# A four-layer attention kernel without its eight products of ones at the start of TensorE's program

### Which function is being tuned?

```python
def _mha(x, kv, Wq, Wk, Wv, mask, causal):
    m = mask[:, None]
    Q = jnp.einsum('bsd,hdk->bhsk', x, Wq) * m
    K = jnp.einsum('bsd,hdk->bhsk', kv, Wk) * m
    V = jnp.einsum('bsd,hdk->bhsk', kv, Wv) * m
    energy = jnp.einsum('bhsk,bhtk->bhst', Q, K)
    lengths = jnp.sum(energy[:, :, 0, :] != 0, axis=-1)
    ...
    score = jax.nn.softmax(energy / jnp.sqrt(jnp.asarray(dk, energy.dtype)), axis=-1)
    out = jnp.einsum('bhst,bhtk->bhsk', score, V) * m
...
mask0 = 1.0 - jnp.all(x == 0, axis=2, keepdims=True).astype(x.dtype)
z = _mha(x, x, Wq1, Wk1, Wv1, mask0, causal=True)
x1 = _layernorm(x + z, ln1_g, ln1_b)
```

### Which lines change?

The two counts of products of ones become zero. The eight products are gone, in both places; the wait of TensorE for the tile of ones stays, and so does the tile, which later steps use as well. No load, no other step and no order changes.

```diff
-WARM_UP = (5, 3)
+WARM_UP = (0, 0)
```

### Where does the old version spend its time?

How to read it: one execution, slowest core, us unless ns; L and a number is a source line. 1 busy time by engine, 2 the same in 40 slices (tenths; PEclk the granted TensorE clock), 3 DMA queues, 4 the chain that set the end, 5 groups by cost and what they waited for, 6 DMA issues and landing times.

```text
span 302.4 us, 8478 instructions; the slowest of 8 cores (297.8 to 302.4 us)
## 1 busy us (share of the span) xinstructions
PE 290.0 (96%) x2968; PEld 248.3 (82%) x2968; DVE 239.2 (79%) x776; ACT 212.0 (70%) x654; POOL 132.8 (44%) x204
## 2 busy tenths in 40 slices
PE   7999998999999999999999999999999999999992
PEld 3887786789867887788989899998888898779881
DVE  4499987788899999997867387797545689979786
ACT  1289998274899999997988584981246478457770
POOL 2110241126625676874538233771302514673772
PEclk9999999999999999999999999999999999999998
DMA  6999997000100000400001200000000000000001
GB/s 159 285 299 179 291 318 304 19 2 3 37 2 0 4 0 2 142 1 2 2 1 27 114 4 2 0 3 2 0 2 1 2 0 3 2 2 1 2 3 69
DMA packets 8826, 17.34 MB, mean 57 GB/s; under 512 B 848, under 2 KB 5712, under 8 KB 8144
## 3 DMA queue, kind: packets, MB, share of 16 engines
q1 hardware_dynamic: 8784, 16.80, 18.8%
HBM read 16.28 MB, written 0.52 MB: 56 GB/s over the span
## 4 chain that ended last, share of the span: by engine, by line
PE 89%; ACT 5%; issue 2%; DMA 2%; DVE 1%; POOLq 0%; SPq 0%; POOL 0%; ACTq 0%; DVEq 0%
PE bank L674 54%; PE bank L679 14%; PE bank L808 6%; PE bank L846 4%; PE bank L684 3%; ACT Pr L1008 3%; PE bank L790 3%; PE bank L870 2%; PE bank L835 2%; DMA W<-w_k 2%; ACT Pr L1025 1%; PE bank L821 1%; ACT Pr L1016 1%; DVE stats L1332 0%; DVE bank L1312 0%
## 5 line engine op out<-in xcount | busy, mean ns | idle before, releaser
L1016 ACT ACTIVATE Pr<-bank,nmax 128x128 f32<-128x128 f32 x256 | 71.2, 405 | 21.6 <-DVE nmax L1278 19.6
L1459 POOL TENSOR_TENSOR Pr<-Pr,prec 128x512 f32<-128x512 f32 x64 | 65.6, 1040 | 34.9 <-DVE prec L1291 34.3
L674 PE MATMUL bank<-XT,W 128*128 128x128 f32 x512 | 66.8, 283 | 2.1 <-DMA W<-w_k 0.9
L674 PEld LDWEIGHTS bank<-XT,W 128*128 128x128 f32 x512 | 62.5, 196 | 7.5 <-issue 4.5
L1278 DVE TENSOR_REDUCE nmax<-bank 128x4 f32<-128x512 f32 x64 | 40.8, 682 | 17.2 <-PE bank L821 8.3
L679 PE MATMUL bank<-C,Pr 128*128 128x128 f32 x384 | 53.1, 275 | 0.3 <-ACT Pr L1008 0.3
L1025 ACT ACTIVATE Pr<-bank 128x512 f32<-128x512 f32 x75 | 42.6, 620 | 12.1 <-PE bank L679 11.9
L679 PEld LDWEIGHTS bank<-C,Pr 128*128 128x128 f32 x384 | 43.7, 142 | 6.7 <-issue 3.7
L1431 POOL TENSOR_SCALAR rstd<-mv 128x1 f32<-128x1 f32 x32 | 6.1, 190 | 96.0 <-DVE mv L1337 95.6
L1285 DVE TENSOR_REDUCE psum<-Pr 128x4 f32<-128x512 f32 x64 | 43.1, 674 | 3.6 <-ACT Pr L1016 2.8
L1008 ACT ACTIVATE Pr<-Pr,nmax 128x128 f32<-128x128 f32 x128 | 40.7, 411 | 2.0 <-DVE nmax L1273 1.9
(11 more groups left out here) (118 smaller groups left out, 485.9 us busy)
## 6 DMA issues: line engine op xcount, KB each, us to landing
RV<-row_vec SPq DMA_DIRECT2D x1, 2304.0 KB, 18.8
W<-w_k SPq DMA_DIRECT2D x5, 256.0 KB, 13.2
W<-w_q SPq DMA_DIRECT2D x5, 256.0 KB, 13.5
W<-w_v SPq DMA_DIRECT2D x5, 256.0 KB, 13.1
W<-w_f SPq DMA_DIRECT2D x1, 1024.0 KB, 14.5
W<-w_g SPq DMA_DIRECT2D x1, 1024.0 KB, 17.6
W<-w_k SPq DMA_DIRECT2D x1, 1024.0 KB, 21.0
W<-w_v SPq DMA_DIRECT2D x1, 1024.0 KB, 14.3
```

Source lines behind the costliest of these rows:

```text
L674: last = pe.matmul(dst, a, b, start=(k == 0), stop=(k == len(lhsTs) - 1))
L1016: last = act.activation(p[:, i * P:(i + 1) * P], scores_of(u)[:, i * P:(i + 1) * P], ACT.Exp, bias=nm[:, i:i + 1])
L1459: pool.tensor_tensor(p, p, on_ring(prec, "sums", u)[:, :].unsqueeze(2).to_broadcast([P, UH, P]), ALU.mult).then_inc(p_scaled, 1)
```

### How fast was the old version?

| | |
|---|---|
| time, median of 3 runs | 301.08 us (300.91 to 301.77) |
| the profiled execution: its own time | 304.08 us |
| the profiled execution: span of the slowest core, core 1 | 302.4 us |
| spans of the other seven cores | 297.8 to 299.3 us (core 3: 299.3) |
| TensorE busy on core 1 | 290.0 us (96%) |
| VectorE, ScalarE busy on core 1 | 239.2 us (79%), 212.0 us (70%) |
| share of TensorE in the chain that ended last, core 1 | 89% |
| mean granted TensorE clock, by core | 0.994 to 0.998 |
| the first 16 products of K and Q, core 3 | from 5.45 us, 2.91 us |
| eviction of the first XT by VectorE, core 1 | from 3.90 us, 0.42 us |

### What was expected?

TensorE was taken as the bottleneck from K on, with the chain of waits on it for 89% of the span. The slow pace added 1.9 us to 301.1 us, giving 303.0 us, range 301.4 to 304.9 us.

### What happened to the run time?

Slower: a run takes 0.86% more time than it did.

Without the products of ones the kernel takes 304.12 us (median of 20 runs) against 301.07 us before (20 runs); the ratio to the kernel before is 1.0086, 95% interval 1.0072 to 1.0100. It is slower, by about 1%. The ratio isn't that of the two medians, which lie 1.0% apart.

What follows compares the result with a forecast made beforehand.

Steps and rivals of the forecast that it cites:

- What the ones are worth as work: Ahead of K, the eight products of ones fill time TensorE would wait; removing them as such frees almost nothing.
- the strongest way to a faster kernel: K on core 0 could start near 4.3 us; if pace rises at once, near 300.0 us; chance of faster 0.04.
- The pace of K and Q of the first sequence: Without ones every core starts K at the slow pace; K and Q on core 0 last about 3.75 us, +1.2 us.
- Whether the pace stays low beyond them: If pace rises some products later, next transposes, K and Q pay too: up to 3 us, likeliest core about 2.
- That nothing gives it back: Behind the first scores the loss stays: core 1 reaches them 2.9 us after core 0, ends 4.5 us after.
- Which core sets the time: In timed runs the slowest core probably had no late weight, so it pays: 301.1 + 1.9 = 303.0 us.

Runs made afterwards that it cites:

- the second execution: Changed kernel without ones, unedited, profiled again beside the kernel before: 304.15 us against 302.11 us, ratio 1.0037.

### Why was the prediction right?

The main cause of the measured slowdown (301.07 to 304.12 us) is that TensorE runs its first real products at half its pace, and on some cores keeps that pace longer. Before, the eight products of ones, made while it waited for loads, brought it to the full pace before or during K and Q of the first sequence on seven of eight cores; without them K and Q take 3.84 us instead of 2.74 (mean of eight cores), and from there to the first scores it is 5.07 us instead of 3.52 in one execution and 4.09 us in another. The same eight products narrowed to 16 columns, 0.57 us of work instead of 3.4 to 3.8, left the kernel at 304.2 us. With more of them (five and ten) K and Q took 1.95 us on every core, and the kernel 302.8 us although K started 2.3 us later than without ones. In a run with only the first five ones, one core that fell back had the same eight products at 2.08 us under a granted clock of 0.50, so the slow pace is that of the lower clock. Point by point:

- **What the ones are worth as work.** Forecast: they stand in a wait for loads, so taking them out frees almost nothing. It held: K started 0.10 us sooner on the mean of eight cores in one execution and no sooner in another. That K on core 0 might be held by them, worth at most 0.35 us, was the strongest way to a faster kernel; if it is there at all, it is in these 0.10 us, and the pace didn't rise at once, as that way needed.
- **The pace of K and Q of the first sequence.** Forecast: from core 1, where the weight k0 came late and the sixteen products took 3.75 us, every core would pay this, +1.2 us. Measured 3.75 to 4.18 us on all eight, +1.10 us on the mean (+1.08 in the second execution).
- **Whether the pace stays low beyond them.** Forecast only as an upper end, up to 3 us in all, with about 2 us for the likeliest core. This was the term that was sized low for the slowest core, as the sum gave it the loss of a typical one. The slow pace went on past K and Q on six of eight cores in one execution (+1.55 us on the mean) and on two of eight in another (+0.56 us); core 0 of the first lost 4.3 us (first scores at 14.97 instead of 10.66 us). Over all counted runs the mean core lost 1.5 to 1.6 us (300.7 against 299.1 and 299.2 us), a little less than the 2 us forecast for the likeliest, and the slowest core lost more. The wait of 0.52 us for the eviction of the second transposes has a part in it: with two products of ones in that break the share of cores at 301.5 us or more fell from 28% to 3%. It isn't enough by itself, as other cores with the same wait go on at the full pace.
- **That nothing gives it back.** Forecast from cores 0 and 1: first scores 2.9 us later, end 4.5 us later. It held, and more exactly than the two cores could show: from the first scores to the end it is 287.2 us before and 287.1 us after on core 0, and within 0.4 us of each other on 52 of 64 cores. Core 1 of the kernel before, which the forecast used, was off by another 1.6 us (4.5 less 2.9) for a reason of its own; the view of waits of that core (who waited, for what, us in total, times, longest) has 1.4 us of it behind the first scores, ended by nothing that the profile shows:

```profile
PE bank L835 <- issue: 1.4, 1, 1.4
```

- **Which core sets the time.** Forecast: the timed runs of before had no core with a late weight, so the slowest core would pay about 1.9 us, 303.0 us in all, 301.4 to 304.9. Measured 304.12 us, +3.05 us between the medians. The range held it; the size was 1.1 us low because the slowest of eight is nearly always one that keeps the slow pace through the break (37% of the cores are at 301.5 us or more, and 18 of the 19 counted runs have one), not a typical one. That the result stayed inside is owed to a range that reached up to a loss of 3.8 us, not to the sum.

The size of the loss isn't the same in the two comparisons: the changed kernel took 304.12 and 304.15 us, the kernel before 301.07 in the one and 302.11 in the other, with ratios of 1.0086 (1.0072 to 1.0100) and 1.0037 (1.0004 to 1.0071). Why the kernel before stood 1 us higher there wasn't settled.

On the size as a whole the Trainium skill, "TensorE: Matmul & The Clock Gate", Part 1, "What's actually happening", calls the penalty of this rise less than 1% of a typical kernel's span and advises against fitting a count of slow products. The measured ratios of 1.0086 and 1.0037 and the differences from core to core agree with both.

### What carries over to other kernels?

Products without use in the wait for the first loads pay when TensorE is the bottleneck behind them: look at how long the first real products take against the same ones later, not at the granted clock alone. They must keep the engine busy and reach up to the real work: eight narrow ones (0.57 us) did nothing here, and five wide ones with a break behind them were left to chance. A short break soon after the real work starts is a place to look at too: filled, it took the slow cores from 28% to 3%, though the gain in time was not clear of the noise. As the time is that of the slowest core, count how often a core falls in the slow group rather than the mean.

### What was not expected of the hardware?

- The granted clock column reads 1.00 in the windows in which products take nearly twice their later time (8 in 2.08 us against 1.16), as long as the pace has not risen yet. Where it had risen and fell again, with only the first five products of ones, the column reads 0.50 for the same 2.08 us. The Trainium skill, "TensorE: Matmul & The Clock Gate", Part 1, "Seeing it yourself", warns that clock gate events in traces of trn2 were seen to be unreliable; the windows at 1.00 agree.
- A pace that has risen can be lost again soon: on that core K took 1.16 us for eight products, a wait of 1.29 us for a weight followed, and Q took 1.66 us and the next eight 2.08. That core's mean granted clock was 0.988; six of 384 cores of the kernel before took 301.9 us or more, each with 0.987 to 0.989, so the same is likely on them, though no trace of theirs shows it.
- The pace can rise while the engine stands idle: behind five products of ones and 2.14 us of idle time the sixteen products of K and Q took 2.02 us on one core, and on another with 1.89 us of idle time 3.75 us.
- A core can keep the slow pace after 4.05 us of work without a break: core 4 of the changed kernel, from 4.61 us, then 0.52 us of waiting for an eviction, and then the next eight products in 2.08 us. Core 6, with 3.75 us of such work and the same wait, took 1.16 us. What decides between the two beyond the break stays open.
- From the first scores to the end the cores take the same time within 0.4 us in 52 of 64 cases, so a core that is late by 1 us there ends late by 1 us.
